# Smaller head outputs and sums, Q/K in three blocks, late entries zeroed by GpSimd, and new instruction orders over four pairs

### What is the reference?

```python
h = gelu(layernorm(patches @ W1 + b1) * ln_w + ln_b) @ W2 + b2       # 196 patches, D = 192
h = concat([cls_tok, h])                                             # 197 tokens
x = layernorm(h)                                                     # 12 heads of 16
score = q @ k.T / 4 + where(causal_upper, -1e9, 0)
h = h + (softmax(score) @ v) @ wo.T
x = layernorm(h)
combine = top2(softmax(x @ Wg.T + bg))                               # 8 experts, rank 16
qkv = x @ Wqkv.T + bqkv + 2 * (((x @ A + ba) * combine) @ Bm + combine @ bb)
h = h + (softmax(q @ k.T / 4) @ v) @ Wproj.T + bproj                 # no mask
```

### Which lines change?

- `av`'s results are copied by DMA, without the unused rows, into a dense tile of 96 rows in two halves (`packed`); the projection contracts two halves instead of three groups.
- The row sums go by DMA into a tile of 108 x 44 (`tot`), VectorE inverts that tile once per layer and pair, and the inverses go through DRAM into `spread`, by DMA. The selection matmul, its PSUM bank's use and the six large reciprocals are gone. GpSimd's divisions become one per layer over 96 x 792.
- Q and K come in three blocks of 128 columns instead of four of 96.
- The mask stays in pass 1. In pass 2 of the causal layer it is dropped, and GpSimd sets the late entries of the exponentials to zero (`zero`), 12 times per pair, before `av` reads them.
- Loads of the images move from SyncE's queue to GpSimd's, per image instead of per pair.
- The orders of all five programs are new. Second-layer stages of pair i-1 now reach into the turn, so a turn touches pairs i-1 to i+2 (the loads i+3), and score slots are named with each stage instead of following the parity of the unit.

```diff
+QK = 2 * D // 3
+QK_BLOCKS = 3
 ...
-        wo_s = [sb("wo1_s", [128, GROUPS, D]), sb("wo2_s", [128, GROUPS, D])]
+        wo_s = [sb("wo1_s", [97, 2, D]), sb("wo2_s", [97, 2, D])]
 ...
-        parts = [sb(f"parts{s}", [FC, 4, PARTS, PT], BF16) for s in range(2)]
-        rest = sb("rest", [FC, 4, PT])
+        parts = [sb(f"parts{s}", [QK, QK_BLOCKS, PARTS, PT], BF16) for s in range(2)]
+        rest = sb("rest", [QK, QK_BLOCKS, PT])
 ...
-        inv = [[sb(f"inv{s}{g}", [128, PT]) for g in range(GROUPS)] for s in range(2)]
+        packed = [sb(f"packed{s}", [2 * 3 * HD + 1, 2, PT]) for s in range(2)]
+        spread = [sb(f"spread{s}", [2 * 3 * HD, 2, PT]) for s in range(2)]
+        tot = [sb(f"tot{s}", [9 * HEADS, PT // 9]) for s in range(2)]
+        inv_d = [nc.dram_tensor(f"inv_dram{s}", (GH, GROUPS * PT), F32, kind="Internal").ap() for s in range(2)]
 ...
+            def stack(s, n, m, r):
+                q8 = (0, Qs[s], Q_SLOTS, slice(0, 128), slice(0, 8))
+                q4 = (0, Qs[s], Q_SLOTS, slice(0, 64), slice(8, HEADS))
+                k4 = (1, Ks[s], K_SLOTS, slice(64, 128), slice(8, HEADS))
+                k8 = (1, Ks[s], K_SLOTS, slice(0, 128), slice(0, 8))
+                if later(n) and r == 0:
                     sp.wait_ge(p2_mm[s].sem, p2_mm[s].at(n - 1, 12))
                     hold_wait(sp)
 ...
+                part = (hi_done[s], mid_done[s], lo_done[s])[r]
+                sp.wait_ge(part.sem, part.at(n, m + 1))
+                for qk, dst, slots, rows, heads in ([q8], [q4, k4], [k8])[m]:
+                    for slot in slots[r]:
+                        sp.dma_start(dst[HD * slot:HD * (slot + 1), heads, :],
+                                     parts[s][rows, m, r, :]).then_inc(stack_in[qk][s].sem, 16)
 ...
+            def pack_heads(s, n):
+                sp.wait_ge(av_copied[s].sem, av_copied[s].at(n, 6))
+                if later(n):
+                    sp.wait_ge(inv_out[s].sem, inv_out[s].at(n - 1, 16))
+                sp.dma_start(tot[s][:, :],
+                             O[s][HD:128:32, :, :].rearrange("h g (p c) -> h (g p) c", p=9)).then_inc(sums_in[s].sem, 16)
+                if later(n):
+                    sp.wait_ge(wo_mm[s].sem, wo_mm[s].at(n - 1, 2))
+                for h in range(GH):
+                    sp.dma_start(packed[s][48 * (h % 2):48 * (h % 2) + 48, h // 2, :],
+                                 O[s][32 * h:32 * h + HD, :, :]).then_inc(packed_in[s].sem, 16)
+            def save_inverse(s, n):
+                sp.wait_ge(inverted[s].sem, inverted[s].at(n, 1))
+                if later(n):
+                    sp.wait_ge(spread_in[s].sem, spread_in[s].at(n - 1, GH * 16))
+                sp.dma_start(inv_d[s].rearrange("h (p c) -> (h p) c", c=PT // 9),
+                             tot[s][:, :]).then_inc(inv_out[s].sem, 16)
+            def spread_sums(s, n):
+                sp.wait_ge(inv_out[s].sem, inv_out[s].at(n, 16))
+                if later(n):
+                    sp.wait_ge(divided[s].sem, divided[s].at(n - 1, 1))
+                for h in range(GH):
+                    sp.dma_start(spread[s][48 * (h % 2):48 * (h % 2) + 48, h // 2, :],
+                                 inv_d[s][h:h + 1, :].to_broadcast([HD, GROUPS * PT])).then_inc(spread_in[s].sem, 16)
 ...
+            def load_x(n, b):
+                if later(n):
+                    pool.wait_ge(patch_mm.sem, patch_mm.at(n - 1, b + 1))
+                    hold_wait(pool)
+                img = x[bass.ds(pool.snap(2 * n + b), 1)].rearrange("o c (g p) w -> c (o p) g w", p=PATCH)
+                for c in range(CHANNELS):
+                    for s in range(2):
+                        r = XR * s + PATCH * c
+                        pool.dma_start(xb[r:r + PATCH, b, :, 0:IMG - QH * s],
+                                      img[c, :, :, QH * s:IMG]).then_inc(x_in[b].sem, 16)
 ...
+            def divide(s, n):
+                pool.wait_ge(packed_in[s].sem, packed_in[s].at(n, GH * 16))
+                pool.wait_ge(spread_in[s].sem, spread_in[s].at(n, GH * 16))
+                pool.tensor_tensor(packed[s][0:96, :, :], packed[s][0:96, :, :], spread[s][:, :, :],
+                                   ALU.mult).then_inc(divided[s].sem, 1)
+            nought = pool.to_reg(0.0)
+            def zero(n, v, a):
+                u = 2 * v + a
+                late = P[0:HALF, u % 4, :].rearrange("p (h c) -> p h c", h=GH)
+                first = a * ROWS[0]
+                pool.wait_ge(exp_done[0].sem, exp_done[0].at(n, u + 1))
+                hold_wait(pool)
+                if a == 0:
+                    pool.memset(late[:, :, HALF:HALF + 1], 0.0)
+                pool.affine_select(late[:, :, first:first + HALF], late[:, :, first:first + HALF],
+                                   pattern=[[0, GH], [1, HALF]], compare_op=ALU.is_ge, fill=nought, base=0,
+                                   channel_multiplier=-1).then_inc(zeroed.sem, 1)
+            def body(i):
 ...
+                if live(i1):
+                    zero(i1, 0, 0)
+                if live(i0):
+                    cut_mid(1, i0, 1)
+                if live(i1):
+                    zero(i1, 0, 1)
+                if live(i0):
+                    cut_lo(1, i0, 1)
+                if live(i1):
+                    zero(i1, 1, 0)
+                if live(i_1):
+                    divide(1, i_1)
+                if live(i1):
+                    zero(i1, 1, 1)
+                if live(i0):
+                    cut_mid(1, i0, 2)
+                if live(i1):
 ...
-            def project(s, n, b, reader):
-                pe.wait_ge(reader[0].sem, reader[0].at(reader[1], reader[2]))
-                pe.wait_ge(divided[s].sem, divided[s].at(n, GROUPS))
+            def project(s, n, b, *held):
+                released(pe, held)
+                pe.wait_ge(divided[s].sem, divided[s].at(n, 1))
                 for a in range(2):
-                    for g in range(GROUPS):
-                        mm = pe.matmul(ps[0:TR, 6 + b, a * D:(a + 1) * D], O[s][:, g, image_cols(b, a * TR, (a + 1) * TR)],
-                                       wo_s[s][:, g, :], start=(g == 0), stop=(g == GROUPS - 1))
+                    for c in range(2):
+                        k = 96 + (s == 1 and c == 1)
+                        mm = pe.matmul(ps[0:TR, 6 + b, a * D:(a + 1) * D],
+                                       packed[s][0:k, c, image_cols(b, a * TR, (a + 1) * TR)],
+                                       wo_s[s][0:k, c, :], start=(c == 0), stop=(c == 1))
                 mm.then_inc(wo_mm[s].sem, 1)
-            def turn_n2(n, b, reader):
 ...
+            def qk1(n, m, *held):
                 if m == 0:
                     pe.wait_ge(n1T_copied.sem, n1T_copied.at(n, 2))
-                if m >= 2:
-                    pe.wait_ge(rest_done[0].sem, rest_done[0].at(n, m - 1))
+                released(pe, held)
                 for c in range(2):
-                    mm = pe.matmul(ps[0:FC, 6 + m % 2, 0:PT], wqkv_s[0][:, c, m * FC:(m + 1) * FC], nT1[:, c, :],
+                    mm = pe.matmul(ps[0:QK, 6 + m % 2, 0:PT], wqkv_s[0][:, c, m * QK:(m + 1) * QK], nT1[:, c, :],
                                    start=(c == 0), stop=(c == 1))
 ...
-            def pass2(s, n, v):
+            def pass2(s, n, v, a, z, *held):
                 b, g = GROUP_ORDER[v]
-                if g == 0:
+                if g == 0 and a == 0:
                     pe.wait_ge(mT_in[s][b].sem, mT_in[s][b].at(n, 16))
-                for a in range(2):
-                    u = 2 * v + a
-                    if u < 2:
-                        pe.wait_ge(max_done[s].sem, max_done[s].at(n, UNITS_BEFORE[s] - 1 + u))
-                    elif u < 4 and UNITS_BEFORE[s] < 12:
-                        pe.wait_ge(max_done[s].sem, max_done[s].at(n, 9 + u))
-                    else:
-                        pe.wait_ge(exp_done[s].sem, exp_done[s].at(n, u - 1))
-                    z, r = u % 2, ROWS[a]
-                    lo = ROWS[0] if (s == 0 and a == 1) else 0
-                    if s == 0:
-                        causal(z, a, 2 + a)
-                    for h in range(GH):
-                        hd = GH * g + h
-                        c0 = (h % 2) * TOK
-                        mm = pe.matmul(ps[0:r, 2 * z + h // 2, c0 + lo:c0 + TOK],
-                                       Ks[s][0:SR + PARTS, hd, tile_cols(2 * b + a)],
-                                       Qs[s][0:SR + PARTS, hd, image_cols(b, lo)], start=(s == 1), stop=True,
-                                       skip_group_check=(s == 0))
-                    mm.then_inc(p2_mm[s].sem, 1)
-            def av(s, n, v, before=None):
+                released(pe, held)
+                r = ROWS[a]
+                lo = ROWS[0] if (s == 0 and a == 1) else 0
+                for h in range(GH):
+                    hd = GH * g + h
+                    c0 = (h % 2) * TOK
```

(254 more changed lines are left out.)

923 lines of the change are left out of this document (456 added, 467 removed).

### What did one profiled run look like?

One profiled execution on the slowest core, in us unless ns is written; L12 is line 12 of the kernel. 1 busy time (PEld: TensorE's weight loads), 2 busy tenths in 40 slices (PEclk: granted clock), 3 DMA queues, 4 the chain that ended last, 5 costly groups with the idle time before them and its releaser, 6 DMA issues.

```text
span 6452.0 us, 131186 instructions
## 1 busy us (share of the span) xinstructions
PE 5727.4 (89%) x45312; PEld 4384.2 (68%) x45312; DVE 3765.2 (58%) x7488; ACT 2302.8 (36%) x4416; POOL 1518.1 (24%) x1943
## 2 busy tenths in 40 slices
PE   4889999998999999988999999989889999989897
PEld 3666766776676776766766767766766777766675
DVE  1455665565656566556655655665565665566565
ACT  1233333333433333333333333334333333333332
POOL 2222222222222222222222222222222222222221
PEclk7899999999999999999999999999999999999998
DMA  3334334334244244243343342442442442433421
GB/s 59 62 57 79 58 60 76 57 64 70 58 70 68 55 75 68 52 78 60 58 76 57 64 75 57 65 70 57 71 68 54 77 66 55 78 61 58 77 53 30
DMA packets 569074, 411.62 MB, mean 64 GB/s; under 512 B 75643, under 2 KB 568355, under 8 KB 569037
## 3 DMA queue, kind: packets, MB, share of 16 engines
q1 hardware_dynamic: 559052, 407.50, 36.9%
q10 hardware_dynamic: 9984, 3.63, 0.4%
HBM read 154.30 MB, written 19.37 MB: 27 GB/s over the span
## 4 chain that ended last, share of the span: by engine, by line
PE 56%; DVE 20%; issue 13%; DMA 6%; ACT 2%; SPq 1%; POOL 1%; DVEq 0%; POOLq 0%; ACTq 0%
PE ps L431 11%; DVE mx L1092 10%; PE ps L647 8%; PE ps L622 7%; PE ps L480 7%; DMA Qs<-mT 6%; PE ps L658 4%; PE ps L559 3%; PE ps L583 3%; DVE inv L1112 3%; PE ps L540 2%; PE ps L541 2%; DVE n L1053 2%; DVE mxp L1101 1%; DVE st L1035 1%
## 5 line engine op out<-in xcount | busy, mean ns | idle before, releaser
L1092 DVE TENSOR_REDUCE mx<-ps 98x4 f32<-98x788 f32 (+2 forms) x1536 | 1297.3, 867 | 567.1 <-PE ps L583 560.0
L1112 DVE RECIPROCAL inv<-ps 128x396 f32<-128x396 f32 x384 | 1008.9, 2627 | 526.8 <-PE ps L658 526.7
L896 ACT ACTIVATE P<-ps 99x788 f32<-99x788 f32 (+2 forms) x1536 | 1063.6, 741 | 625.9 <-PE ps L622 623.3
L622 PE MATMUL ps<-Qs,Ks 99*99 99x197 bf16 (+2 forms) x6144 | 757.5, 260 | 124.4 <-DVE mx L1092 123.2
L431 PE MATMUL ps<-w_s,xb 96*98 96x192 f32 (+1 forms) x4096 | 767.6, 341 | 57.5 <-DMA xb<-in_x 57.5
L622 PEld LDWEIGHTS ps<-Qs,Ks 99*99 99x99 bf16 (+1 forms) x6144 | 625.2, 138 | 256.2 <-DVE mx L1092 151.1
L583 PE MATMUL ps<-Ks,Qs 96*98 96x197 bf16 (+2 forms) x6144 | 726.3, 245 | 78.4 <-DVE mx L1092 57.8
L431 PEld LDWEIGHTS ps<-w_s,xb 96*98 96x98 f32 (+1 forms) x4096 | 725.5, 257 | 91.8 <-issue 57.5
L559 PE MATMUL ps<-mask_s,idb_s 99*99 99x198 bf16 (+1 forms) x3072 | 553.6, 262 | 261.2 <-DVE mx L1092 110.2
L363 POOL TENSOR_TENSOR O<-O,inv 128x396 f32<-128x396 f32 x384 | 392.5, 1022 | 1655.0 <-DVE inv L1112 1655.0
L1085 DVE TENSOR_TENSOR rest<-ps,parts 96x396 f32<-96x396 f32 x512 | 288.7, 564 | 783.7 <-ACT parts L859 783.7
(11 more groups left out here) (96 smaller groups left out, 6496.3 us busy)
## 6 DMA issues: line engine op xcount, KB each, us to landing
Qs<-parts SPq DMA_DIRECT2D x1536, 74.2 KB, 2.7
Ks<-parts SPq DMA_DIRECT2D x1536, 74.2 KB, 2.7
xb<-in_x SPq DMA_DIRECT2D x384, 196.0 KB, 9.1
xb<-in_x SPq DMA_DIRECT2D x384, 189.0 KB, 10.3
out<-outb SPq DMA_DIRECT2D x256, 73.5 KB
Qs<-mT ACTq DMA_DIRECT2D x256, 13.9 KB
out<-outb SPq DMA_DIRECT2D x128, 0.8 KB
w_s<-in_w SPq DMA_DIRECT2D x1, 582.0 KB
```

The lines of the kernel that those rows point to most:

```text
L622: mm = pe.matmul(ps[0:r, 2 * z + h // 2, c0 + lo:c0 + TOK], Ks[s][0:SR + PARTS, hd, tile_cols(2 * b + a)], Qs[s][0:SR + PARTS, hd, image_c ...
L896: nc.scalar.activation(dst, score_slot(u % 2, ROWS[a], lo, TOK - lo), ACT.Exp, scale=SCALE).then_inc(exp_done[s].sem, 1)
L1092: dve.tensor_reduce(mx[0:ROWS[a], b, a, GH * g:GH * (g + 1)].rearrange("p (k h) -> p k h", k=2), score_slot(u % 2, ROWS[a], 0, keys), AX_X ...
L1112: dve.reciprocal(inv[s][g][:, :], ps[:, 4, 0:PT]).then_inc(inverted[s].sem, 1)
```

### How long did it take before?

| | before |
|---|---|
| measured, median of 3 | 6480.15 us |
| profiled execution | 6453.81 us, span 6452.0 us |
| mean granted TensorE clock | 0.937 (0.95 from 2000 to 4000 us) |
| busy, whole span: PE, DVE, ACT, POOL | 89%, 58%, 36%, 24% |
| busy in 2000 to 4000 us: PE, DVE, ACT, POOL | 1817.28, 1200.72, 735.26, 477.45 us |
| chain that ended last | PE 56%, DVE 20%, issue 13%, DMA 6% |

### Did it help?

Run time went down by 6.9%.

| | before | after |
|---|---|---|
| measured, median | 6478.71 us | 6031.95 us (6025.56 to 6035.27) |
| ratio after / before | | 0.931 (0.9294 to 0.9327) |
| profiled span | 6452.0 us | 6030.5 us |
| mean granted TensorE clock | 0.937 | 0.916 |
| TensorE not busy (span less PE busy) | 724.6 us | 987.5 us |

What follows compares the result with a forecast made beforehand. TensorE was taken to bound the loop, busy 1817 of 2000 us; removing 343 us (17%) scaled 6480 us to 5370 us, and 60 us for pipeline fill and new waits made 5430 us, range 5220 to 5780 us.

Steps and rivals of the forecast that it cites:

- The work taken from TensorE: Matmuls removed from TensorE's loop: 343 of 2000 us, 17%, or 16.7 us of a turn, coming off nearly whole.
- sums: The row sums' matmuls on TensorE go entirely: 106 us of the 2000 us stretch.
- projection: Projection on TensorE contracts two halves instead of three groups: a third of 174, 58 us of 2000 us.
- Q and K blocks: Three blocks instead of four on TensorE: 34 us in the first layer, 57 us in the second, of 2000 us.
- masks: Half of TensorE's mask matmuls, of 88.7 and 87.6 us, go: 88 us of 2000 us.
- with half a turn to hide in: Packing, the inverses' way through DRAM and image loads: latencies that half a turn hides.
- 60 for the 24: The 60 us added to the forecast time for a longer fill of the pipeline and some new waits.
- The zeroing on GpSimd: Twelve zeroings per pair at 1.02 us each, 12 us of a turn of 81 us, for which GpSimd has room.
- the feared way of zeroings behind other work: Zeroings queue in GpSimd's order; TensorE waits 1.5 us for each of twelve, about 6530 us; chance of slower 0.07.
- The small inversion through a DMA detour: The inverses' way through DRAM is a hidden latency; VectorE loses 320 us of reciprocals off the path.

### Why was the prediction right or wrong?

The direction was right: less work on TensorE made the kernel faster. The size was not: 5430 us were forecast, 6032 us measured, outside the range of 5220 to 5780 us. Two steps failed, and the second is the larger: a burst of image loads held up a 14 KB transfer that TensorE waits for in each turn of the loop, which cost some 370 to 410 us.

**The work taken from TensorE (sums, projection, Q and K blocks, masks) was priced at 343 of 2000 us, some 1,110 us in all; it was mis-sized by about a quarter.** I added the busy times of groups of matmuls. But neighbouring matmuls overlap: the groups of the kernel before add up to 2280 us in 2000 us, where TensorE as a whole was busy 1817 us. (One of the groups, too, was read as about 76 us where it is 67.8.) Its timeline shows a pair of mask matmuls that lasts 0.34 us, with the next group 0.17 to 0.19 us later:

```profile
3001.61 0.34 PE L559 MATMUL ps<-mask_s,idb_s 99*99 99x198 bf16 x2
3001.80 0.50 PE L622 MATMUL ps<-Qs,Ks 99*99 99x197 bf16 x4
3002.14 0.34 PE L559 MATMUL ps<-mask_s,idb_s 98*98 98x196 bf16 x2
3002.31 0.35 PE L622 MATMUL ps<-Qs,Ks 99*98 99x98 bf16 x4
```

The Trainium skill bears on such records (Perfetto Trace Analysis, "Tensor Engine Instruction (MATMUL, LD_WEIGHTS)"): the end that the profiler gives a matmul is computed and not observed. By that rule starts are the safer measure, and the trace agrees, with steps of 0.17 to 0.19 us under durations of 0.34 us. Removing the 24 mask records per turn from the kernel before took 144 us of TensorE's busy time, not 284 us (88.15 of 2000 us, times 6452), and 72 us of the time: much of the rest came back as waits (idle time rose by 53 us).

The wider Q/K blocks of the second layer also cost more each. At the full clock, two of its three groups of matmuls of 396 columns go on after 0.67 us per pair at 96 output rows, and after 0.76 to 0.77 us at 128, as the timeline after shows; the third went from 0.70 to 0.73 us (medians over each whole trace). Twelve pairs less nine are then 1.4 us per turn, where 2.8 us had been counted. In the first layer the pairs hardly grew: 0.665 us before and after where another group follows, 0.743 and 0.769 us where the same one does.

```profile
3053.02 0.93 PE L660 MATMUL ps<-nT,wqkv_s 105*128 105x396 f32 x2 [0.57 <-ACT nT L1024]
3053.79 0.83 PE L661 MATMUL ps<-hwT,wlora_s 128*128 128x396 f32 x2
3054.55 0.27 PE L710 MATMUL ps<-idb_s,mxp 99*36 99x99 bf16 x2
```

**The image loads were taken for latencies "with half a turn to hide in", and nothing was added for them; that was wrong, and this is the main cause of the missing gain.** They hide their own time, but not what they do to others. With the loads cut to one partition in sixteen the kernel took 5622.8 us, and with all bytes loaded but the second image's six loads issued as three and three, some 13 us apart, 5628.2 us, against 6032 us. As ratios to the kernel before, run beside each, these are 0.873, 0.874 and 0.931, so some 370 us by the ratios and 405 us by the times lie in the moment at which 1.2 MB are issued, and none that shows in their volume. In the changed kernel the burst filled the 16 DMA engines for 10 us, the packets of the 14 KB of turned maxima ended 6.3 us after their issue for the usual 1.7 to 2.0, TensorE stood some 4 us in a turn, and then ran 5 us at 1.2 GHz. It had other work for only 3.6 us after that issue (3009.4 to 3013.0 us). The first image's six loads are as large a burst (1.18 MB, 2989.4 to 2999.1 us of the same turn), but no maxima are issued during it, and in the kernel with the split loads it stayed whole. Against that kernel the collision is 239 us of idle time (987.5 to 748.7 us) and 169 us of busy time (5043.0 to 4873.6 us), for the same instructions; the clock was at 1.2 GHz for 1021 us of the changed kernel's trace and for 635 us of the other's.

The ledger in profiled spans: 6452 us, less 854 us of TensorE's busy time without the collision (5727.4 to 4873.6, at a mean clock of 0.937 and 0.944), plus 24 us of idle time, is 5622 us, the kernel with split loads; plus 408 us of the collision is 6030 us. The prediction had 1,110 for the 854, 60 for the 24 and nothing for the 408.

**What held.** The zeroing on GpSimd took 0.54 us (and 0.11 us more in every second one) for an estimate of 1.02 us and is no wait that matters. No matmul of TensorE waited for it (L457), and the weight loads of the product with V waited 1.5 us in 2000 us:

```profile
L747 PEld LDWEIGHTS ps<-P,V 128*32 128x32 f32 x4224 | 113.8, 113 | 78.3 <-issue 30.5 <-POOL P L457 1.5
```

With the mask back in pass 2 and the zeroing left out the kernel took 6106.9 us, 75 us more. The loads that GpSimd now issues did hurt, but not by the feared way of zeroings behind other work. The small inversion through a DMA detour costs nothing that shows: VectorE sits idle 4.5 us before it in the changed kernel, held up by the same burst, but with it moved behind the next maximum the time stayed at 6029.8 us. The profile had named that maximum as what released TensorE after its 4 us; with the maximum early, TensorE waited as long for the transfer of the turned maxima.

The Trainium skill has the shared engines (DMA: Bandwidth & Descriptors, "Issuing engines are not separate DMA queues"): transfers of all issuing engines run on the same 16 DMA engines and interleave with each other. The sharing is what the runs show. Interleaving the trace shows only in part: in 8 us with 324 packets of GpSimd's queue there was none of the six transfers that SyncE and ScalarE issued in that time, while with the loads at the end of the turn 262 and 432 packets of two queues ran side by side for 8 us.

Not settled: why the other queues' packets stood still in the one case. The kernel before also had one maxima transfer per turn that ended 5.1 us after its issue (median), issued while its loads from SyncE's queue were running, and pass 2 waited only 23.3 us in 2000 us for the turned maxima: in a turn of its trace TensorE had other work for 5.1 us after the issue (3067.9 to 3073.0 us), where the new order leaves 3.6 us. So the queue that issues the loads is not shown to be at fault, the new order's smaller slack is probably part of the cost, which no run took apart, and loads from SyncE in the new order were not tried.

### What carries over to other kernels?

Price removed matmuls from start to start, or by the change of the engine's whole busy time, never by summing groups' busy times; and expect some of it to come back as waits for whoever feeds the engine (for the masks 144 us of busy time gave 72 us). When a change moves a large load in time or to another queue, list every small transfer that the critical engine waits for and see which of them falls within the load's burst. Breaking the burst into pieces that end before such a transfer is due was worth 6 to 7% here, while moving it whole to an apparently free place cost 4 to 5%.

### What did the runs show of the hardware?

- A burst of 1.2 MB in six loads from GpSimd's queue took 10 us, about 120 GB/s, and of the transfers issued behind it the one of 14 KB ended 6.3 us (median) and those of 74 KB landed 8.4 us after their issue.
- A stop of TensorE of 4 us was followed by 5 us at a granted clock of 0.50, during which a pair of 192-column float32 matmuls took 0.64 us from start to start for 0.33 us at full clock; in all the collision cost 169 us in slower matmuls beside 239 us in waiting.
- Pairs of float32 matmuls with 396 moving columns took 14 to 15% longer at 128 output rows than at 96 in two groups of the second layer (0.76 and 0.77 for 0.67 us), and 0 to 4% longer in the first layer, where the step also depends on which group follows.
